# First attention of a four-part block: full-row products for the maxima, row halves for the probabilities, and one list of eight units

**Profile.** The page is one execution under the profiler, slowest core; times in us unless marked ns, Lnnn a source line. Parts: engine busy times, 40 slices in busy tenths (PEclk is TensorE's granted clock), DMA queues, the critical chain, the costliest instruction groups (busy, mean ns, idle before and its releaser), DMA issues.

```text
span 1707.8 us, 26131 instructions
## 1 busy us (share of the span) xinstructions
PE 1549.5 (91%) x8910; PEld 1219.1 (71%) x8910; DVE 1070.1 (63%) x2877; ACT 878.4 (51%) x1902; POOL 77.8 (5%) x70
## 2 busy tenths in 40 slices
PE   3338999879999899999979999999999989998998
PEld 3235555555554688888868888888888877887887
DVE  7966666347665254344678888888888854333333
ACT  5522666524666322333237777777777763332322
POOL 3330000010000010000310000000000000000000
PEclk9555999977999899999989999999999999999999
DMA  6440000000000310000000000000000031000000
GB/s 224 163 200 1 2 1 2 1 2 1 1 2 1 134 31 1 0 0 0 0 13 1 1 1 1 1 1 1 1 2 1 1 149 50 1 13 14 1 13 13
DMA packets 19966, 44.59 MB, mean 26 GB/s; under 512 B 7552, under 2 KB 17408, under 8 KB 18304
## 3 DMA queue, kind: packets, MB, share of 16 engines
q1 hardware_dynamic: 19840, 42.96, 6.8%
HBM read 27.23 MB, written 15.73 MB: 25 GB/s over the span
## 4 chain that ended last, share of the span: by engine, by line
PE 81%; DVE 11%; issue 4%; ACT 3%; POOL 0%; DVEq 0%; ACTq 0%; POOLq 0%
PE ps L1231 10%; PE ps L1233 10%; PE ps L1232 10%; PE ps L1468 6%; PE ps L1178 6%; PE ps L1494 5%; PE ps L1294 5%; PE ps L1310 4%; PE ps L1323 4%; PE ps L1388 4%; PE ps L1387 3%; PE ps L1385 3%; PE ps L1459 2%; DVE nmax L893 2%; PE ps L1457 2%
## 5 line engine op out<-in xcount | busy, mean ns | idle before, releaser
L893 DVE TENSOR_REDUCE nmax<-ps 128x1 f32<-128x512 f32 (+3 forms) x304 | 192.7, 660 | 102.3 <-PE ps L1297 69.0
L966 DVE TENSOR_TENSOR prod<-gel,ps 128x512 f32<-128x512 f32 x128 | 88.0, 687 | 216.4 <-PE ps L1233 214.9
L590 ACT ACTIVATE prob<-ps 128x1024 f32<-128x1024 f32 (+1 forms) x192 | 152.1, 812 | 98.1 <-PE ps L1313 69.2
L518 ACT ACTIVATE inh<-prod 128x512 fp32r<-128x512 f32 x128 | 80.8, 631 | 219.8 <-DVE prod L966 219.8
L1294 PE MATMUL ps<-kTa,qTa 128*128 128x512 f32 (+3 forms) x384 | 162.3, 471 | 8.8 <-DVE nmax L893 5.4
L619 ACT ACTIVATE gel<-ps 128x512 f32<-128x512 f32 x128 | 76.3, 596 | 164.5 <-PE ps L1233 164.3
L684 ACT ACTIVATE prb<-prb,nmb 128x192 f32<-128x192 f32 x256 | 113.3, 444 | 82.9 <-DVE nmb L1118 82.9
L969 DVE TENSOR_TENSOR inl<-prod,inh 128x512 fp32r<-128x512 f32 x128 | 92.4, 722 | 89.3 <-ACT inh L518 89.3
L1388 PE MATMUL ps<-wdh,inh 128*128 128x256 f32 x512 | 144.8, 283 | 0.0
L1387 PE MATMUL ps<-wdl,inh 128*128 128x256 f32 x512 | 144.8, 283 | 0.0
L1385 PE MATMUL ps<-wdh,inl 128*128 128x256 f32 x512 | 144.4, 282 | 0.0
(11 more groups left out here) (226 smaller groups left out, 3566.5 us busy)
## 6 DMA issues: line engine op xcount, KB each, us to landing
wb_keep<-wTs SPq DMA_DIRECT2D x1, 5120.0 KB, 18.9
wTb<-wb_keep SPq DMA_DIRECT2D x1, 5120.0 KB, 18.3
wqr<-L_attn_b_wq SPq DMA_DIRECT2D x1, 2048.0 KB, 11.3
wor<-L_attn_b_wo SPq DMA_DIRECT2D x1, 2048.0 KB, 14.2
X<-L_attn_a_x SPq DMA_DIRECT2D x1, 2048.0 KB, 10.3
wd_keep<-wdl SPq DMA_DIRECT2D x1, 2048.0 KB, 6.3
wd_keep<-wdh SPq DMA_DIRECT2D x1, 2048.0 KB, 10.8
wlow_keep<-wgl SPq DMA_DIRECT2D x1, 2048.0 KB, 15.2
```

What stands on the lines that cost most here:

```text
L590: act.activation(prob[:, step % 2, 2 * v:2 * v + 2, 0:w], ps[:, 3 + 2 * v:5 + 2 * v, 0:w], ACT.Exp)\
L893: dve.tensor_reduce(nmax[:, i, half, h0:h0 + nh], ps[:, 1 + n % 2, 0:nh * w].rearrange("p (h k) -> p h k", h=nh), AX.X, ALU.max, negate=Tr ...
```

**Old kernel.**

| | us |
|---|---|
| median of three runs | 1707.96 |
| profiled execution, its own time | 1709.61 |
| span of the profile | 1707.8 |
| PE busy | 1549.5 (91%) |
| DVE busy | 1070.1 (63%) |
| ACT busy | 878.4 (51%) |
| POOL busy | 77.8 (5%) |

**Computes.**

```python
EMB_DIM, NUM_HEADS, HEAD_DIM = 256, 16, 16
q = (x @ Wq).reshape(Bsz, Tlen, H, D)      # 16 heads of queries
k = x @ Wk                                 # one head of keys, 16 wide
v = x @ Wv                                 # one head of values
scores = jnp.einsum('bihd,bjd->bhij', q, k) / jnp.sqrt(jnp.float32(D))
scores = jnp.where(causal, scores, -jnp.inf)
attn = jax.nn.softmax(scores, axis=-1)
out = jnp.einsum('bhij,bjd->bihd', attn, v).reshape(Bsz, Tlen, C)
return out @ Wo + bo
```

**Patch.** The four heads of a unit are now two pairs: a pair's two heads stand in rows 0 to 63 and 64 to 127 of one query tile (qTa), and there are two key tiles, one with the keys in the upper rows and zeros in the lower, one the other way round (kTa). The maxima multiply full rows, so that the zeros drop the other head; S multiplies 64 rows for each head, one head's on the upper and the other's on the lower half. The transposed scores get no mask: GpSimd zeroes the lower triangle of the probabilities in SBUF with affine_select before V. GpSimd also lays out the queries (P), which VectorE did before. A transpose turns two heads at once. The two-batch loop is replaced by one straight list of eight units, in which the projections of batch 1 and the output of batch 0 are items like the others. The low weights wdl are brought back in four quarters after the attention, where only the second half was brought back before; wul is put away and brought back as well.

```diff
@@ the plan, new lines
+POOL_CONST = 10
+MAXES = []
+for i in range(TB):
+    for half in range(i // CT + 1):
+        w = min(C, (i + 1) * P - half * C)
+        MAXES += [(i, half, hh, pairs) for pairs in ([(0, 1)] if 2 * w <= C else [(0,), (1,)]) for hh in range(2)]
+
+
+def max_width(n):
+    i, half, hh, pairs = MAXES[n]
+    w = min(C, (i + 1) * P - half * C)
+    return w, half * C + w == (i + 1) * P
+
+
+UNITS = B * QUADS
+LEAD = 1.0
+    def project(b):
+        items = []
+        for a in range(2):
+            items += [("L", b, a)] if b == 0 else []
+            items += [("N", b, a), ("X", b, a)] + [("Q", b, a, t) for t in range(CT)]
+        return items + [("B", b), ("KP", b), ("P", b * QUADS), ("K", b, 0), ("K", b, 1)]
+
+    def maxima(u):
+        items = [("T", u, 0)] if u % QUADS == 0 else []
+            if i % 2 == 0 and i < TB - 2:
+                items.append(("T", u, i // 2 + 1))
+            units = [("M", u, n) for n, m in enumerate(MAXES) if m[0] == i]
+            if i == CT + 1 and u % QUADS == 0:
+                units.append(("P", u + 1))
+            if i == TB - 1 and u % QUADS < QUADS - 1:
+                units.insert(4, ("T", u + 1, 0))
+            if i % CT == CT - 1:
+                items.append(("F", u, i // CT))
+        for n in range(2):
+            items.insert(items.index(("F", u, 0)) + 5 + n, ("R", u, 0, n))
+    def output(b, a):
+        return [("A", b, a, 0), ("A", b, a, 1)] + [("Y", b, a, t) for t in range(CT)]
+
+    def cost(item):
+        if item[0] == "M":
+            return 0.1 + len(MAXES[item[2]][3]) * max_width(item[2])[0] / 960
+        return {"N": 1.7, "X": 1.6, "Q": 0.5, "KP": 1.2, "K": 0.6, "F": 0.6}.get(item[0], 0.2)
+
+    widths = [C - P * max(0, step - CT * (step >= CT) - CT * (step >= CT)) for step in range(STEPS) for v in range(2)]
+    times = [0.1 + 2 * w / 960 for w in widths]
+    first = maxima(0)
+    at = first.index(("R", 0, 0, 1)) + 1
+    plan = project(0) + first[:at]
+    for u in range(UNITS):
+        items = maxima(u + 1) if u + 1 < UNITS else []
+        turn = [("R", u, 1, 0), ("R", u, 1, 1)] + ([("P", u + 2)] if u % QUADS < QUADS - 2 else [])
+        if u == 0:
+            items = first[at:] + turn + items
+        late = []
+        if u % QUADS == QUADS - 1 and u + 1 < UNITS:
+            items = project(u // QUADS + 1) + items
+        if u % QUADS == 0 and u:
+            late = output(u // QUADS - 1, 0) + output(u // QUADS - 1, 1)
+        total, done = sum(cost(i) for i in items), 0.0
+            plan.append(("S", u, n))
+            if n == 2 and u:
+                plan.append(("O", u - 1, 1))
+            if u and n in (4, 5):
+                plan.append(turn.pop(0))
+                plan += turn if n == 5 else []
+            if u in (1, UNITS - 2) and n in (6, 14):
+                plan.append(("L", 1 if u == 1 else 2, n // 8))
+            if u == UNITS - 1 and n == 12:
+                plan.append(("N", 2, 0))
+            goal = LEAD + total * sum(times[:n + 1]) / sum(times)
+            while u == 0 and n == 2 * CT - 2 and turn[-1] in items:
+                done += cost(items[0])
+                plan.append(items.pop(0))
+                done += cost(items[0])
+            if n >= 6 and late:
+                plan.append(late.pop(0))
+                plan.append(("V", u, step - 1))
+                    plan.append(("C", u, 0))
+                    plan.append(("O", u, 0))
+        assert not late
+        plan += [("V", u, STEPS - 1), ("C", u, 1)]
+    plan.append(("O", UNITS - 1, 1))
+    return plan + output(B - 1, 0) + output(B - 1, 1)
+
+def counts(of):
+
+    total, at = 0, {}
+    for item in PLAN:
+        if of(item):
+            total += of(item)
+            at[item] = total
+    return at
+
+
+TURNED = counts(lambda i: i[0] in "TR")
+MASKED = counts(lambda i: i[0] == "S" and (i[2] // 2 < CT or i[2] // 2 >= 2 * CT))
...
@@ -180,7 +229,6 @@
         identr = sb("identr", [P, P], F32R)
         identb = sb("identb", [P, P], BF16)
         causal = sb("causal", [P, P], BF16)
-        causalT = sb("causalT", [P, P], BF16)
         started = sb("started", [P, 16], BF16)
         window = sb("window", [P, 2, 2, KEYS], BF16)
         stats = sb("stats", [P, CT, 6], F32)
@@ -190,9 +238,6 @@
         mean = sb("mean", [P, TILES], F32)
         rstd = sb("rstd", [P, TILES], F32)
         rtmp = sb("rtmp", [P, CT], F32)
-        s = ExitStack()
-        qm = sb("qm", [P, TB, 4, 32], F32R, s)
-        s.close()
         xn = sb("xn", [P, CT, E], F32)
         s = ExitStack()
...
-        qkv = sb("qkv", [P, TB, QKV], F32, mid)
-        qpad = sb("qpad", [P, TB, 4, P], F32R, mid)
-        qTa = sb("qTa", [P, 2, 4, T], F32R, mid)
-        kTa = sb("kTa", [P, T], F32R, mid)
-        vpad = sb("vpad", [P, TB, 32], F32, mid)
-        nmax = sb("nmax", [P, TB, 2, 4], F32, mid)
-        rec = sb("rec", [P, CT, 4], F32, mid)
-        both = ExitStack()
-        prob = sb("prob", [P, 2, 4, C], F32, both)
-        both.close()
         xTh1 = sb("xTh1", [P, 2, C], F32R, mid)
         xTl1 = sb("xTl1", [P, 2, C], F32R, mid)
+        qpad = sb("qpad", [P, 2, TB, 4, HALF], F32R, mid)
+        vpad = sb("vpad", [P, B, TB, 32], F32, mid)
+        qkv = sb("qkv", [P, B, TB, QKV], F32, mid)
+        qTa = sb("qTa", [P, 2, 2, T], F32R, mid)
+        nmax = sb("nmax", [P, 2, TB, 2, 4], F32, mid)
+        rec = sb("rec", [P, CT, 4], F32, mid)
+        prob = sb("prob", [P, 2, 4, C], F32, mid)
         mid.close()
         s2 = ExitStack()
...
+            sp.wait_ge(sem("sT_mm"), QUADS * EXPS)
+            sp.dma_start(wul[:, :, :].rearrange("p a b -> p (a b)").bitcast(F32), wlow_keep[:, 1, :]).then_inc(sem("wul_back"), 16)
             sp.wait_ge(sem("x_updated"), FROM + DONE_A)
-            sp.dma_start(wdl[:, NT // 2:, :].rearrange("p a b -> p (a b)").bitcast(F32),
-                         wd_keep[:, NT * E + NT // 2 * E:]).then_inc(sem("wdl_back"), 16)
+            for q in range(4):
+                w = NT // 4 * E
+                sp.dma_start(wdl[:, q * NT // 4:(q + 1) * NT // 4, :].rearrange("p a b -> p (a b)").bitcast(F32),
+                             wd_keep[:, NT * E + q * w:NT * E + (q + 1) * w]).then_inc(sem(f"wdl_back{q}"), 16)
             sp.dma_start(wTb[:, :], wb_keep).then_inc(sem("wb_back"), 16)
...
@@ -463,20 +508,54 @@
             pool.wait_ge(sem("lo_ready"), 24)
             pool.wait_ge(sem("wb_kept"), 16)
-            one = ident[:, :].rearrange("p (a b k) -> p a b k", a=1, b=1).broadcast_to([P, TB, 4, P])
-            pool.tensor_tensor(qpad[:, :, :, :], one, one, ALU.subtract)
-            pool.memset(vpad[:, :, :], 0.0).then_inc(sem("pads"), 1)
-            pool.wait_ge(sem("wdl_kept"), 16)
+            one = ident[:, 0:HALF].rearrange("p (a b k) -> p a b k", a=1, b=1)
+            ones = one.broadcast_to([P, 2 * TB, 4, HALF])
+            pool.tensor_tensor(qpad[:, :, :, :, :].rearrange("p n t h k -> p (n t) h k"), ones, ones, ALU.subtract)\
+                .then_inc(sem("pads"), 1)
+            pool.memset(vpad[:, :, :, :], 0.0).then_inc(sem("pads"), 1)
+            pairs = ident[:, :].rearrange("p (a k) -> p a k", a=1).broadcast_to([P, 2 * TB, P])
+            for b in range(B):
+                pool.wait_ge(sem(("wul_kept", "wdl_kept")[b]), 16)
+                pool.tensor_tensor(kTa[b][:, :, :].rearrange("p n (t k) -> p (n t) k", k=P), pairs, pairs, ALU.subtract)\
+                    .then_inc(sem("pads"), 1)
             pool.memset(kpad[:, :, :], 0.0).then_inc(sem("pads"), 1)
-            pool.wait_ge(sem("pads"), 2)
-            pool.memset(kpad[:, :, 16:18], 1.0)
-            pool.memset(vpad[:, :, 16:17], 1.0).then_inc(sem("pads"), 1)
-            pool.wait_ge(sem("bo_in"), 16)
-            for b in range(B):
-                pool.wait_ge(sem("ln_ready"), 2 * (b + 1))
-                v = X[:, b * TB:(b + 1) * TB, :]
-                pool.tensor_tensor(v, v, bob[:, :].rearrange("p (a e) -> p a e", a=1).broadcast_to([P, TB, E]),
-                                   ALU.add).then_inc(sem("bias_added"), 1)
+            pool.wait_ge(sem("pads"), 5)
+            pool.memset(kpad[:, :, :].rearrange("p t (c k) -> p t c k", c=2)[:, :, :, 48:50], 1.0)
+            pool.memset(vpad[:, :, :, 16:17], 1.0).then_inc(sem("pads"), 1)
+            zero = one[:, :, :, 0:2].broadcast_to([P, TB, 4, 2])
+            for item in PLAN:
+                kind, args = item[0], item[1:]
+                if kind == "B":
+                    b, = args
+                    if b == 0:
+                        pool.wait_ge(sem("bo_in"), 16)
+                    pool.wait_ge(sem("ln_ready"), 2 * (b + 1))
+                    v = X[:, b * TB:(b + 1) * TB, :]
+                    pool.tensor_tensor(v, v, bob[:, :].rearrange("p (a e) -> p a e", a=1).broadcast_to([P, TB, E]),
+                                       ALU.add).then_inc(sem("bias_added"), 1)
+                elif kind == "P":
+
+                    u, = args
```

(193 more changed lines are left out.)

346 lines of the change are left out of this document (109 added, 237 removed).

**Effect.** The edit cost 1.7% of the run time.

The kernel after took 1736.92 us (median, 1731.58 to 1737.86) against 1707.76 us before: 1.0166 times the time before, 95% interval 1.0144 to 1.0188. It is 29 us slower, where 77 us less were forecast.

What follows compares the result with a forecast made beforehand. TensorE was taken to fill the overlapped phases, VectorE and GpSimd not to bound. Attention 55 + 7 x 40 + 20 + 22 + 25 = 402 against 485 us, 83 less; 6 given back, 77 less: 1631 us, range 1600 to 1665.

Steps and rivals of the forecast that it cites:

- 83 were forecast: First attention: 402 us forecast against 485 us, 83 us less.
- no price was put on an idle TensorE: Overlapped units: VectorE keeps some 25 us of maxima a unit, 0.69 us each, so it doesn't bound.
- the row halves as a saving of 3.8 us a unit: Probability products: 64-row products run two at a time if the halves overlap, 18,432 columns, 3.8 us saved per phase.
- an overlapped unit of 40 us: Attention phases: each falls from 47.5 to 40 us through fewer masks, paired 64-row products and eight fewer transposes.
- the sum: First attention: lead-in 55 + 7 x 40 + 20 + last probabilities 22 + last output 25 = 402 us.
- what the units must also hold: Seven overlapped units: 7 x 40 us, plus only some 20 us of projection and output work mixed in.
- the lead-in: Start of the first attention, before the overlapped units: 55 us, from 105 to 160 us.
- 0.65 estimated: GpSimd in the attention: 0.65 us for a mask of 256, 10 us a unit, under the 40 us.
- The rival that the prediction named: Attention: a GpSimd mask takes about 3 us, 53 us a unit, 1727 us in all; slower had chance 0.05.
- the 85 us that were to become one unit of 40 and 20 us of other work: Batch change: 22 + 18 + 15 + 30 = 85 us become one more overlapped phase, some 20 us of other work mixed in.
- the prediction gave back a few us: First feed-forward waits for low weights and GpSimd's queue may cost a little more: 6 us given back.

**Why the prediction was wrong.**

It was forecast that one straight list of eight units, 64-row products two at a time, and masks on GpSimd would make the kernel 77 us faster. It became 29 us slower: 1736.9 against 1707.8 us.

**The main cause of the slowdown is that TensorE's granted clock fell, for two reasons that nearly add up.** The 64-row probability products cost 26 us: with full rows instead, and nothing else changed, the kernel took 1710.6 us. The layernorm moments among the maxima cost 17 us: moved to other places they left 1720.3 us; about a third of that cost was TensorE standing idle, the rest the half clock behind it. With both undone the kernel took 1695.4 us, 0.9951 times the kernel before. Worked out from the clock of the eight stretches between the first exponential and the end of the last unit, TensorE was at half clock for about 140 us of them, against 57 before the change; if half clock costs half of such time, that is an estimate of 41 us.

**Even without these two the forecast fails.** With both undone the attention part ended 6 us earlier than before the change (the feed-forward's first gelu at 582.8 against 588.7 us), where 83 were forecast, and the other gain, 8 us, lies behind it, most of it at one place of the second feed-forward where TensorE had stood idle and no longer does. Full rows and moved moments give back 41 of the 106 us between forecast and result; the rest is in the steps below.

**Step that failed first: no price was put on an idle TensorE.** VectorE was said not to bound, because its sum of some 25 us of maxima a unit fits into 40. The sum is right (26.3 us busy in unit 5, an undisturbed one, with neither moments nor batch change in it), but order counts. The diff puts two pieces of layernorm moments into unit 1 and two into unit 6. Each is about 4.3 us of small VectorE instructions; TensorE waited 4.7 us behind one of them and then ran at 0.50 of its clock (1.2 GHz) for 10 us and more. Units 1 and 6 took 59.0 and 60.4 us, and 44.2 and 44.1 with the pieces moved. The clock falls behind such a piece with full-row products too. In the kernel before, these pieces stood beside the last probabilities of a batch, where no maxima wait for VectorE.

**Step that failed: the row halves as a saving of 3.8 us a unit.** The halves do overlap: two 64-row products of 512 columns take 0.43 us, one takes 0.42. But the prediction had no price for changing between 64 and 128 rows. About 0.2 us of the 0.42 doesn't depend on the columns, and the way in costs 0.1 us more. Behind transposes the pair comes out 0.06 us longer than two full-row products (1.02 against 0.96 us, transposes included), and only behind value products shorter, by 0.14 us. At full clock the two forms made no difference, 44.2 us a unit either way. Worse, the clock came back later: in the same 30 us of unit 0 (172 to 202 us) TensorE was busy 27.4 us at clock 0.50 to 0.52 with 64-row products, and 24.9 us at 0.73 and then 0.97 with full rows. In all seven kernels of the new plan that were profiled, unit 0 was at 0.64 to 0.71 with 64-row products and at 0.83 to 0.94 with full rows. That the 64-row products keep the clock down is shown by that exchange; why they do is open: no run measured it apart.

The Trainium skill (TensorE: Matmul & The Clock Gate, Part 1) says that activity releases the throttle. The falls behind the idle gaps agree with that. The row halves don't follow from busy time alone, since the busier of the two kernels kept the half clock.

**Step that failed: an overlapped unit of 40 us.** It was first mis-read: cut at the exponentials, a unit of the kernel before takes 43.3 us and not 47.5. And it didn't shrink. In an undisturbed unit TensorE's busy time fell by 3 us (42.7 to 39.7), and its idle time grew by 4 us (0.6 to 4.5), of which 2.8 us are nine waits for VectorE to empty a bank of maxima. In the same unit of the kernel before TensorE had no such wait. Products that were taken away turned into waits: with half the columns in each maximum VectorE's busy time fell from 26.3 to 17.3 us, TensorE's products stayed, and the unit fell from 44.2 to 40.9 us. Each unit is 4 us above what the sum had, 29 us over seven.

**Step that failed: what the units must also hold.** The sum had 7 x 40 + 20 = 300 us between the first exponential and that of the last unit. Measured were 421. Besides the 29 us above, unit 0 took 31 us more than an undisturbed one: the lead-in ends half way through its own maxima, and 28 more maximum products run in this stretch than in another unit (76 against 48; with their masks 312 products against 267). The first unit came 15 us earlier for that, so it was counted once as gain and never as work. The projection of batch 1 and the output of batch 0 took 47 us beyond two undisturbed units, not 20. TensorE was idle for 16.9 of the 79.4 us with the projection; 5.7 us of that is one wait, for VectorE's copy of the values. Units 1 and 6 make up 31 us, unit 2 has 3. That is the 121 us between 300 and 421. The half clock is inside these figures: with both causes undone unit 0 took 66.3 us, still 22 more than an undisturbed unit.

**Right.** GpSimd's masks are short (0.41 us each, 0.65 estimated) and don't bound: all waits of value products for them are 4.8 us, and with full rows they are worth 12 us against masks on TensorE (1710.6 against 1722.7 us). The rival that the prediction named, a mask of 3 us, is not how the kernel got slower. The straight list does save the batch change: units 3 and 4 went from 148.7 to 135.3 us, and the first exponential comes 15 us earlier, though the 85 us that were to become one unit of 40 and 20 us of other work gave back far less. The first feed-forward, for which the prediction gave back a few us, took the same time as before within 0.2 us from its first gelu to its last (268.0 against 268.2).

**What to carry to other kernels.**

Before work of another engine is put among products that wait for it, compare the longest single piece, not the sum, with what TensorE has queued: here a gap of 3 to 5 us cost itself and then 10 us or more at half clock. Small tiles that run two at a time pay for each change between tile shapes, on the way in and on the way out (together about 0.2 us here), and one pair at a time between full-row products saved nothing; whether long runs of them pay was not measured. Where TensorE is busy for 98% of a stretch and hands its results to an engine that empties banks, taking products away can leave the stretch as long as it was; look for what waits next.

**What the runs showed of the hardware.**

- With a full-row mask product behind every 64-row product the kernel took 1834.0 us; the same masks behind full-row products, 1722.7 us. The row shape alone is worth 111 us there.
- One 64-row product of 512 columns holds a full-row product off for 0.42 us, two on the two halves for 0.43 us, a full-row product of 512 columns its mask for 0.31 us; 64 rows follow a full-row mask after 0.16 us, full rows after 0.04 us.
- TensorE can be nearly always busy and stay at half clock: 14.82 of 15 us busy at 0.52, with 64-row products among full-row ones.
- After idle gaps of 3.08, 4.29 and 4.72 us the granted clock was 0.50.
- GpSimd's affine_select of 128 x 256 took 0.41 us, and its copies of 128 x 512 with a change of type 0.61 us.
